# Attention on TensorE: each head's score product, half a unit of the first pass and that head's product with V in turns

## The diff under test

The three parts of a step are cut by head. Before, a step was: score products of head 0 and 1, both halves of a first-pass piece, the extra products if any, V products of head 0 and 1. After, it is: score product of head 0, first half of the piece, V product of head 0; score product of head 1, second half of the piece, V product of head 1; then the extra products. In steps with two V items per head both follow in turn. The first half still waits for the maxima of the piece two before, and the piece is announced after its second half. No instruction is added or left out, and the other engines' programs stay as they are.

```diff
--- before.py
+++ after.py
@@ -554,32 +554,32 @@
         if k - 2 in self.m_slots:
             e.wait_ge(self.sem["m_dve"], self.m_slots[k - 2] + 1)
 
-    def pe_p1(self, e, g):
+    def pe_p1(self, e, g, h):
 
         s = self.sem
         m, j = g // 16, g % 16
         t, hp, cc, b = j // 4, j // 2 % 2, j % 2, m // 8
         tt = 4 * b + t
-        if j == 0:
+        if j == 0 and h == 0:
             e.wait_ge(s["kb_in%d" % (m % 3)], 32 * (m // 3 + 1))
             e.wait_ge(s["c_skew%d" % (m % 2)], 32 * (m // 2 + 1))
-        if g >= 2:
+        if g >= 2 and h == 0:
             e.wait_ge(s["mx"], g - 1)
         w0, w1 = self.window(tt)
         lo, hi = 128 * tt - 32 + w0, 128 * tt - 32 + w1
         q = self.qmt(m, hp) + t * 128
-        for h in range(2):
-            c0 = cc * 1024 + h * 512
-            lo_c, hi_c = max(lo, c0), min(hi, c0 + 512)
-            o = self.pss[g % 2]
-            x = e.matmul(o[:, h * 512:h * 512 + 512], self.qm[:, q:q + 128],
-                         self.kb[:, self.kbt(m, hp) + c0:self.kbt(m, hp) + c0 + 512],
-                         start=True, stop=lo_c >= hi_c)
-            if lo_c < hi_c:
-                cb = m % 2 * CBW + 96 + (hp * 4 + t) * CB + lo_c - (128 * tt - 32)
-                x = e.matmul(o[:, lo_c - cc * 1024:hi_c - cc * 1024], self.ident[:, :],
-                             self.cbuf[:, cb:cb + hi_c - lo_c], start=False, stop=True)
-        x.then_inc(s["p1"], 1)
+        c0 = cc * 1024 + h * 512
+        lo_c, hi_c = max(lo, c0), min(hi, c0 + 512)
+        o = self.pss[g % 2]
+        x = e.matmul(o[:, h * 512:h * 512 + 512], self.qm[:, q:q + 128],
+                     self.kb[:, self.kbt(m, hp) + c0:self.kbt(m, hp) + c0 + 512],
+                     start=True, stop=lo_c >= hi_c)
+        if lo_c < hi_c:
+            cb = m % 2 * CBW + 96 + (hp * 4 + t) * CB + lo_c - (128 * tt - 32)
+            x = e.matmul(o[:, lo_c - cc * 1024:hi_c - cc * 1024], self.ident[:, :],
+                         self.cbuf[:, cb:cb + hi_c - lo_c], start=False, stop=True)
+        if h == 1:
+            x.then_inc(s["p1"], 1)
 
     def pe_s2(self, e, g, hp):
 
@@ -601,23 +601,22 @@
                          self.ident[:, c:128], start=False, stop=(t == near[-1]))
         x.then_inc(s["p2"], 1)
 
-    def pe_av(self, e, a):
+    def pe_av(self, e, a, hp):
 
         s, n, i = self.sem, a // 16, a % 16
         b = n // 8
         u = self.order(b)[i]
-        for hp in range(2):
-            if i == 0 and hp == 0:
-                e.wait_ge(s["vb_in%d" % (n % 2)], 64 * (n // 2 + 1))
-            if i == 0 and n:
-                e.wait_ge(s["nrm"], 2 * n - 1 + hp)
-            e.wait_ge(s["p2_act"], self.k_s[a, hp] + 1)
-            pt = (2 * a + hp) % NPT * 512
-            for j, (t0, t1, slot) in enumerate(self.av_parts(b, u)):
-                vt = (n % 2 * 22 + slot) * WIN + hp * 64
-                x = e.matmul(self.av(hp)[:, t0 * 128:t1 * 128], self.vb[:, vt:vt + 128],
-                             self.pt[:, pt + t0 * 128:pt + t1 * 128], start=(i == 0 and j == 0), stop=False)
-            x.then_inc(s["av"], 1)
+        if i == 0 and hp == 0:
+            e.wait_ge(s["vb_in%d" % (n % 2)], 64 * (n // 2 + 1))
+        if i == 0 and n:
+            e.wait_ge(s["nrm"], 2 * n - 1 + hp)
+        e.wait_ge(s["p2_act"], self.k_s[a, hp] + 1)
+        pt = (2 * a + hp) % NPT * 512
+        for j, (t0, t1, slot) in enumerate(self.av_parts(b, u)):
+            vt = (n % 2 * 22 + slot) * WIN + hp * 64
+            x = e.matmul(self.av(hp)[:, t0 * 128:t1 * 128], self.vb[:, vt:vt + 128],
+                         self.pt[:, pt + t0 * 128:pt + t1 * 128], start=(i == 0 and j == 0), stop=False)
+        x.then_inc(s["av"], 1)
 
     def pe_u(self, e, n):
 
@@ -641,25 +640,25 @@
         for m in range(3):
             for q in range(4):
                 self.pe_f(e, m, q)
-        for g in range(16):
-            self.pe_p1(e, g)
-        self.pe_m(e, 0)
-        for g in range(16, LEAD):
-            self.pe_p1(e, g)
+        for g in range(LEAD):
+            self.pe_p1(e, g, 0)
+            self.pe_p1(e, g, 1)
+            if g == 15:
+                self.pe_m(e, 0)
         for g in range(NG + 3):
-            if g < NG:
-                self.pe_s2(e, g, 0)
-                self.pe_s2(e, g, 1)
+            for hp in range(2):
+                if g < NG:
+                    self.pe_s2(e, g, hp)
                 if g + LEAD < NG:
-                    self.pe_p1(e, g + LEAD)
-                if self.f_at(g):
-                    self.pe_f(e, g // 16 + 3, g % 16 - 9)
-                if self.m_at(g):
-                    self.pe_m(e, g // 16 + 1)
-                if self.w_at(g):
-                    self.pe_wsum(e)
-            for a in self.av_items(g):
-                self.pe_av(e, a)
+                    self.pe_p1(e, g + LEAD, hp)
+                for a in self.av_items(g):
+                    self.pe_av(e, a, hp)
+            if self.f_at(g):
+                self.pe_f(e, g // 16 + 3, g % 16 - 9)
+            if self.m_at(g):
+                self.pe_m(e, g // 16 + 1)
+            if self.w_at(g):
+                self.pe_wsum(e)
             if g >= 16 and g % 16 == 2:
                 self.pe_u(e, g // 16 - 1)
```

## The program it belongs to

```python
def _L0_attn_ref(x, Wq, Wk, Wv, Wo, b_o, rel_k_emb, rel_v_emb):   # x: (8, 2048, 1024), 16 heads of 64, MAX_REL 32
    Q = (x @ Wq.T).reshape(B, S, H, dk)
    K = (x @ Wk.T).reshape(B, S, H, dk)
    V = (x @ Wv.T).reshape(B, S, H, dk)
    rel_idx = jnp.clip(pos[None, :] - pos[:, None], -MAX_REL, MAX_REL) + MAX_REL
    rel_k = rel_k_emb[rel_idx]
    rel_v = rel_v_emb[rel_idx]
    scores = jnp.einsum('bihd,bjhd->bhij', Q, K) * inv_sqrt_dk
    scores = scores + jnp.einsum('bihd,ijd->bhij', Q, rel_k) * inv_sqrt_dk
    attn = jax.nn.softmax(scores, axis=-1)
    ctx = jnp.einsum('bhij,bjhd->bihd', attn, V)
    ctx = ctx + jnp.einsum('bhij,ijd->bihd', attn, rel_v)
    return ctx.reshape(B, S, D) @ Wo.T + b_o

def _L0_ffn_ref(x, w1, conv_w, conv_b, w2):                      # hidden size 4096
    h = bit_linear(x, w1)                                        # rows quantised to int8 steps, weights ternary
    h = depthwise_conv1d(h.transpose(0, 2, 1), conv_w, conv_b).transpose(0, 2, 1)
    return bit_linear(jax.nn.silu(h), w2)

x = _layernorm(x + _L0_attn_ref(x, ...))
x = _layernorm(x + _L0_ffn_ref(x, ...))
```

## Where the time went without the edit

| | before |
|---|---|
| time, median of 3 runs | 2321.38 us (2318.25 to 2385.31) |
| span of the profiled execution, slowest core | 2311.2 us (cores: 2291.4 to 2311.2 us) |
| busy, PE / DVE / ACT / POOL | 1692.9 / 1546.5 / 984.6 / 495.4 us |
| mean granted TensorE clock, by core | 0.874 to 0.887 |

### Its profile

One profiled execution on the slowest core, in us unless ns is written; L12 is line 12 of the kernel. 1 busy time (PEld: TensorE's weight loads), 2 busy tenths in 40 slices (PEclk: granted clock), 3 DMA queues, 4 the chain that ended last, 5 costly groups with the idle time before them and its releaser, 6 DMA issues.

```text
span 2311.2 us, 30938 instructions; the slowest of 8 cores (2291.4 to 2311.2 us)
## 1 busy us (share of the span) xinstructions
PE 1692.9 (73%) x8304; PEld 760.0 (33%) x8450; DVE 1546.5 (67%) x2016; ACT 984.6 (43%) x1653; POOL 495.4 (21%) x495
## 2 busy tenths in 40 slices
PE   4399338678778888888888878653758867967856
PEld 2144103233333434444443433221323323423322
DVE  6034338677777777777777774587577778678772
ACT  0012216556567777777777766100332222312300
POOL 2000011111114655555555551221000000000000
PEclk9699759788789999999999998876878989978967
DMA  9848963556558778787878874644100102103121
GB/s 160 174 134 208 255 153 93 131 138 127 131 127 180 160 160 176 180 165 168 167 172 183 165 153 80 198 137 133 54 1 19 37 19 101 37 10 110 32 106 55
DMA packets 263500, 287.91 MB, mean 125 GB/s; under 512 B 168297, under 2 KB 213354, under 8 KB 262826
## 3 DMA queue, kind: packets, MB, share of 16 engines
q1 hardware_dynamic: 233258, 239.78, 41.4%
q0 software_dynamic: 30080, 46.15, 10.9%
HBM read 200.59 MB, written 76.09 MB: 120 GB/s over the span
## 4 chain that ended last, share of the span: by engine, by line
PE 46%; DVE 22%; issue 12%; DMA 8%; SPq 6%; ACT 6%; DVEq 1%; ACTq 0%; POOL 0%; POOLq 0%
PE pss L595 9%; PE pss L575 7%; PE pss L1187 6%; DMA wst<-w_in 5%; PE pss L1204 5%; PE psm L618 4%; PE psc L618 4%; DVE mxc L761 4%; PE pss L426 3%; DVE acc L1328 2%; ACT pt L693 2%; SPq L294 2%; PE psc L1204 2%; DVE h L1306 2%; PE pss L600 1%
## 5 line engine op out<-in xcount | busy, mean ns | idle before, releaser
L693 ACT ACTIVATE pt<-pss 128x512 bf16<-128x512 f32 x1024 | 563.6, 595 | 276.9 <-PE pss L595 163.0
L761 DVE TENSOR_REDUCE mxc<-pss 128x1 f32<-128x1024 f32 x512 | 618.4, 1217 | 68.7 <-PE pss L575 65.5
L595 PE MATMUL pss<-qm,kb 128*128 128x512 bf16 x976 | 364.1, 397 | 138.3 <-ACT pt L693 76.5
L575 PE MATMUL pss<-kb,qm 128*128 128x512 bf16 x988 | 330.7, 404 | 25.1 <-DVE mxc L761 23.2
L1187 PE MATMUL pss<-xqt,w1q 128*128 128x512 bf16 x995 | 257.4, 417 | 104.7 <-DVE h L1306 102.3
L1254 ACT ACTIVATE h<-pss,cb,cw 128x512 f32<-128x512 f32 x128 | 98.7, 777 | 418.8 <-PE pss L1187 360.1
L1204 PE MATMUL pss<-w2s,xq 128*128 128x512 fp8e4 x768 | 219.0, 396 | 21.6 <-DVE y L1376 13.0
L760 DVE COPY sraw<-pss 128x192 f32<-128x192 f32 (+1 forms) x288 | 95.2, 331 | 198.7 <-PE pss L580 101.4
L595 PEld LDWEIGHTS pss<-qm,kb 128*128 128x128 bf16 x1024 | 100.7, 100 | 343.6 <-issue 302.0
L618 PE MATMUL psm<-pt,vb 128*128 128x512 bf16 (+3 forms) x694 | 207.7, 346 | 5.5 <-DVE qt L801 4.5
L618 PE MATMUL psc<-pt,vb 128*128 128x512 bf16 (+2 forms) x687 | 206.2, 348 | 4.5 <-DVE qt L801 2.9
(11 more groups left out here) (159 smaller groups left out, 2209.7 us busy)
## 6 DMA issues: line engine op xcount, KB each, us to landing
wst<-w_in SPq DMA_DIRECT2D x128, 512.0 KB, 6.0
kb<-k_d SPq DMA_DIRECT2D x64, 256.0 KB, 4.1
w2s<-w2q_d SPq DMA_DIRECT2D x32, 512.0 KB, 3.6
f_d<-fbuf POOLq DMA_DIRECT2D x64, 192.0 KB, 4.2
cbuf<-f_d POOLq DMA_DIRECT2D x64, 192.0 KB, 3.8
u_d<-pw SPq DMA_DIRECT2D x64, 192.0 KB, 5.1
xr<-x_in SPq DMA_DIRECT2D x16, 512.0 KB, 3.7
x_d<-xr SPq DMA_DIRECT2D x16, 512.0 KB, 2.6
```

The lines of the kernel that those rows point to most:

```text
L575: x = e.matmul(o[:, h * 512:h * 512 + 512], self.qm[:, q:q + 128], self.kb[:, self.kbt(m, hp) + c0:self.kbt(m, hp) + c0 + 512], start=True ...
L595: x = e.matmul(o, self.kb[:, kt:kt + 128], self.qm[:, q:q + 512], start=True, stop=not near)
L693: e.activation(self.pt[:, x % NPT * 512:x % NPT * 512 + 512], self.p2(k), AF.Exp).then_inc(s["p2_act"], 1)
L761: e.reduce_max(self.mxc[:, c:c + 1], self.pss[g % 2][:, :], axis=AX).then_inc(s["mx"], 1)
```

## On the chip

The kernel now needs 0.99% more time.

| | before | after |
|---|---|---|
| time, median | 2320.85 us (4 runs) | 2342.14 us (2330.91 to 2350.56, 4 runs) |
| ratio to before | | 1.0099, 95% interval 1.007 to 1.0128 |
| profiled execution, slowest core | 2311.2 us | 2329.4 us (its own time 2330.91 us) |
| busy, PE / DVE / ACT / POOL | 1692.9 / 1546.5 / 984.6 / 495.4 us | 1705.5 / 1549.4 / 1014.9 / 495.5 us |
| mean granted TensorE clock, by core | 0.874 to 0.887 | 0.868 to 0.876 |

The change made the kernel 1.0% slower; a gain of 1.9% had been forecast. Lines after the first-pass function moved up by one: L574 is what L575 was, L692 what L693 was. In some executions the cores of one die are granted a lower clock and take longer; every ratio here leaves those out.

A forecast was written before the change was run, and what follows sets the result against it. TensorE's stream was taken to bound attention. Gains of 1.8 and 0.3 us less 0.7 us gave 1.4 us per unit, times 32 units 45 us (1.9%): 2277 us, 8 times in 10 between 2235 and 2318 us.

The forecast's parts named there:

- What bounds the kernel: In attention, TensorE's own stream was said to set the pace: busy 84% from 700 to 1200 us.
- The expected gain at the score product: Spacing the score products was to remove three quarters of the 2.4 us per unit waited for the exponential: 1.8 us.
- The wait for the copy of the maxima: TensorE's score product waits 1.4 us per unit for VectorE's copy; more products ahead were to save 0.3 us.
- VectorE as the price: VectorE's 1.38 us a step, close to TensorE's, and a first-pass buffer held longer were to cost 0.7 us per unit.
- the way to the other side: Denser TensorE gets less clock in attention, 0.97 to 0.88: some 2.6 us per unit, 2360 us; over 2% slower given 0.06.

## Review

### Why the prediction was wrong

Attention runs in 32 units, each with 16 steps. In a step TensorE makes two score products (one for each head), a piece of the first pass (the products whose maxima VectorE takes) and the products with V, and ScalarE takes the exponential of each score. A fall is a stretch in which TensorE's granted clock is 0.50 (1.2 GHz) instead of 1.00.

**The outcome's main cause.** The kernel became 1.0% slower because TensorE's clock fell more often behind its pause, and because in the new order a fall costs more. In step 3 of each unit ScalarE spends a while on the normalisation of the last one, TensorE waits (busy 0.75 to 1.53 of the 3 us before a fall), and then its clock may fall to 1.2 GHz just as its next dense products come. The old order had 9.9 such falls per core in units 9 to 28, the new one 13.0, and the time at the lower level rose from 33.7 to 51.6 us; a fall made a unit 1.1 us longer in the old order and 1.7 us in the new. Units 9 to 15 went from 226.4 us at a granted clock of 0.977 to 233.5 us at 0.939, and steps 5 and 6 alone hold more than that whole difference: 3.07 to 3.66 us and 1.81 to 2.54 us on average, 1.32 us a unit, against the 1.01 us a unit by which these units grew. Three kinds of kernel show the cause for units 9 to 15. With the old order back in only steps 4, 5 and 6 the time was 0.9981 of before instead of 1.0099, and units 9 to 15 took 225.4 us at 0.977. With the pause filled by repeated score products the falls nearly ended (1.6 and 0.75 per core), and the new order was no longer behind: 227.1 against 229.5 to 230.7 us in units 9 to 15 on cores without a fall. With part of the first pass left out, both orders had a clock of 0.93 there, and were 1.8 us apart.

**Units 1 to 7**, 8.7 us longer, show the same place and a less complete account. Steps 5 and 6 grew by 0.85 and 0.27 us a unit, and their time at the lower level in steps 3 to 7 went from 21.8 to 33.7 us per core. With the pause filled in both orders it was 6.8 and 4.3 us, and 2.3 of the 8.7 us were left (291.9 against 289.6 us). But with the old order back in steps 4 to 6 these units took 289.8 us though their whole time at the lower level, 98.0 us, was nearer to the changed kernel's 102.8 than to the 85.7 us of before; and with part of the first pass left out they took 298.1 and 293.6 us in the two orders at the same clock (0.816 and 0.817). So the number of falls is only part of it there. That a fall costs more in the new order would fit this, but was measured in later units only. TensorE also waited for VectorE's maxima more there (20.6 against 14.1 us from 385 to 640 us), and with the old order back in steps 4 to 6 14.6 us. How the 8.7 us divide stays open.

**What bounds the kernel: right in part.** TensorE's order alone moved the time. But TensorE does not set the pace everywhere: in step 3 ScalarE does (3.77 us in both orders), and in the steps where ScalarE has a second job its turn sets the step, as the rows below show.

**The expected gain at the score product: the mis-sized term.** The forecast took 1.8 us a unit from the waits for the exponential, as if spacing the two score products could only loosen them. In units without a fall the whole gain is 0.3 us, from 31.89 to 31.57 us. The waits grew from 59.7 us (51 times) to 75.9 us (136 times) in 800 us. The step that was missed is what the spacing does to ScalarE. Its rows in step 6 of unit 19, at the same clock, first the kernel before and then the changed one (start, length, instruction, idle before):

```profile
1044.61 1.08 ACT L693 ACTIVATE pt<-pss 128x512 bf16<-128x512 f32 x2 [1.53 <-PE pss L595]
1045.58 0.84 ACT L702 ACTIVATE pw<-sraw 128x768 bf16<-128x768 f32 x1
1046.35 1.09 ACT L693 ACTIVATE pt<-pss 128x512 bf16<-128x512 f32 x2
```

```profile
1054.94 0.60 ACT L692 ACTIVATE pt<-pss 128x512 bf16<-128x512 f32 x1 [0.28 <-PE pss L595]
1055.81 0.60 ACT L692 ACTIVATE pt<-pss 128x512 bf16<-128x512 f32 x1 [0.27 <-PE pss L595]
1056.30 0.83 ACT L701 ACTIVATE pw<-sraw 128x768 bf16<-128x768 f32 x1
1057.03 2.45 ACT L692 ACTIVATE pt<-pss 128x512 bf16<-128x512 f32 x4
```

Two scores at hand pass through ScalarE in 1.08 us. Spaced, the second comes later, ScalarE stands idle 0.27 us in between, and its extra job (the exponential of the band, the keys near the diagonal) and the next step's scores start later: the step takes 2.09 us (1054.94 to 1057.03) instead of 1.74 us (1044.61 to 1046.35). Where ScalarE has nothing but exponentials, the spacing gained: step 7 went from 1.38 to 1.20 us, step 5 from 2.62 to 2.35 us. In steps 6 and 8, which have the band, it lost 0.36 and 0.17 us, and in 10 to 12, which have the extra copies, about 0.1 us each. With the scores put back to back again, steps 6 and 8 returned to 1.74 and 1.70 us.

**The wait for the copy of the maxima: right, and a little small.** The first score product of a unit waits for a copy by VectorE. 0.3 us a unit was forecast; the wait fell from 34.7 to 22.9 us over 24.5 units, 0.5 us a unit, and step 14 from 2.96 to 2.55 us.

**VectorE as the price: too large where the clock was high.** 0.7 us a unit was set aside, because VectorE's 1.38 us a step was called close to TensorE's. It was not: 32.5 us a unit is 2.0 us a step. In 600 to 1400 us the first pass waited 7.8 us for VectorE instead of 3.7 us, 0.2 us a unit. A wait of the same size was left out: the product with V, now earlier in its step, waited 9.0 us for VectorE's normalisation instead of 3.8 us, 0.2 us a unit.

**The clock: named as the way to the other side, for the wrong reason, and at nothing in the sum.** The forecast argued that a denser TensorE is granted less. Its own rows spoke against this: TensorE was busy 74% at a clock of 0.83 from 400 to 600 us, and 84% at 0.97 from 700 to 900 us. All 183 falls in units 9 to 28 of the two kernels follow idle time; filling the idle time ended nearly all of them though it added work, and taking work away raised their number (9.9 to 12.8 in the old order). This is what the Trainium skill, "TensorE: Matmul & The Clock Gate", states in the section "What's actually happening": "the default state is throttled, and activity releases the throttle". The trace agrees, with TensorE busy 0.75 to 1.53 of the 3 us ahead of the falls, though the same pause stands in units without a fall. The Trainium skill, in the section "HAM oscillation — how this bites in real kernels" of the same page, describes the loss as one that repeats with every tile whose wait lets the clock go; here it repeated with every unit (units 9 to 14) or every second one. That the 2360 us of this way to the other side lie near the 2342 us measured is luck.

**What stays open.** The pause is in both orders, step 3 takes 3.77 us in both, and TensorE's busy time in it is the same in units with and without a fall. Why it brings a fall in each of units 9 to 14 in the new order and in every second unit in the old wasn't isolated. With part of the first pass left out, the old order too had a fall in nearly each of units 9 to 14, so small shifts of what surrounds the pause are enough. The rows of before show that the clock was low where TensorE was less busy, but not that the new order would bring more falls.

### What to carry to other kernels

Read the granted clock by stretch and look at what TensorE did just before each fall: in this kernel it was a wait for another engine, so the thing to shorten is that wait, and a reordering around it can cost more through the clock than it gains in order: 0.3 us a unit gained without a fall, and still 7.1 us lost in seven units. Before spacing out the producers of a serial engine, look for the steps in which that engine has a second job: handing it two pieces together took 1.08 us and let the job start, spacing them made the step 0.36 us longer. Judge an order from units without a fall and from units with one separately, since their mean hid both effects here (31.89 against 31.57 us without a fall, 32.95 against 33.30 us with one).

### What was not expected of the hardware

Removing work can leave the time where it was through the clock: with part of the first pass left out, a unit without a fall was 0.5 us shorter, but units 9 to 15 of the old order took 230.3 us instead of 226.4 us, and the kernel 1.0001 (0.9972 to 1.003) of the time before. The same pause brings a fall in one unit and none in the next: in the kernel before, the falls come in every second unit on all 8 cores. And the falls are locked to the program: of the changed kernel each of the 8 cores had 13 in units 9 to 28, all in step 4 or 5, and each of units 9 to 14 had one on at least seven cores.
